# A transformer block on one core: the loop over the middle batches written out, and three counting semaphores removed

### Which function is being tuned?

```python
# attention, on x = layernorm(x); h = 16 heads, dk = 16
q, k, v = proj(Wq), proj(Wk), proj(Wv)
q, k = _rope(q, pos, inv_freq), _rope(k, pos, inv_freq)
scores = einsum('bhqd,bhkd->bhqk', q, k) / sqrt(dk)
weights = softmax(where(causal_mask, -inf, scores))
attn = einsum('bhqk,bhkd->bhqd', weights, v) -> heads joined -> @ Wo.T
# feed-forward, on x = layernorm(x); wg, wu, wd = integers / 127
h = silu(x @ wg.T) * (x @ wu.T)
y = h @ wd.T
# whole
x = x + attention(layernorm(x));  x = x + ffn(layernorm(x))
```

### What does the change do?

The loop of turns 3 to 6 is replaced by the turns one after another, so that every batch number is a Python integer and every wait has a constant value. The increments of `max_due`, `store_due` and `load_due` and the three semaphores are removed. The data operations, their order and the tiles are the same.

```diff
--- before.py
+++ after.py
@@ -40,7 +40,6 @@
 SIL_SLOTS = 3
 SLOTS = 1152
 TURN_AFTER = 5
-LOOP_FROM = 3
 
 
 
@@ -91,13 +90,9 @@
 
 
 
-    least = shift * per + count
-    if isinstance(batch, int):
-        if batch * per + least > 0:
-            eng.wait_ge(sem, batch * per + least)
-    else:
-        assert LOOP_FROM * per + least > 0
-        eng.wait_ge(sem, batch * per + least)
+    value = batch * per + shift * per + count
+    if value > 0:
+        eng.wait_ge(sem, value)
 
 
 def ring_free(eng, sem, uses, banks, batch, shift, k):
@@ -205,7 +200,6 @@
 
         names = """wqkv_in wo_in wg_in wu_in wd_in c_in x_in res_in out_sent parts_sent0 parts_sent1 stack_in0 stack_in1 stack_in2 stack_in3
             m_in0 m_in1 m_in2 m_in3
-            max_due store_due load_due
             ones_col low_most low_sum low_all low_flag
             iden hidden ones_low ones_high half_set vones w_cast w_hi w_lo
             stat1 aggr1 var1 root1 norm1 stat2 aggr2 var2 root2 norm2
@@ -236,13 +230,8 @@
             turn(0)
 
         def turns(eng, turn):
-            for b in range(1, LOOP_FROM):
+            for b in range(1, NB + 2):
                 turn(b)
-            with eng.Fori(LOOP_FROM, NB - 1) as b:
-                turn(b)
-            turn(NB - 1)
-            turn(NB)
-            turn(NB + 1)
 
         @block.sync
         def _(sp):
@@ -262,7 +251,6 @@
 
 
                 wait_for(sp, E["qk_low"], 4, b, d, t + 1)
-                sp.sem_inc(E["store_due"], 1)
 
                 for g in (2 * (t // 2), 2 * (t // 2) + 1):
                     wait_for(sp, E[f"stack_in{g}"], 2 * 16, b, d, 0)
@@ -275,7 +263,6 @@
 
                 for t in (0, 1):
                     wait_for(sp, E[f"parts_sent{t}"], 96, b, d, 48 * (g // 2 + 1))
-                sp.sem_inc(E["load_due"], 1)
                 wait_for(sp, E["t_full"], T_USES, b, d - 1, UNITS * (g + 1))
                 heads = slice(G * (g % 2), G * (g % 2 + 1))
                 for t, dst in ((2 * (g // 2), qs), (2 * (g // 2) + 1, ks)):
@@ -518,7 +505,6 @@
             def row_max(b, d, g, u):
                 use, r, v = max_use(g, u), u // 5, u % 5
                 wait_for(dve, E["s_full"], S_USES, b, d, use + 1)
-                dve.sem_inc(E["max_due"], 1)
 
                 def most(i, j, at):
```

### Where does the old version spend its time?

How to read it: one execution, slowest core, us unless ns; L and a number is a source line. 1 busy time by engine, 2 the same in 40 slices (tenths; PEclk the granted TensorE clock), 3 DMA queues, 4 the chain that set the end, 5 groups by cost and what they waited for, 6 DMA issues and landing times.

```text
span 696.0 us, 13064 instructions
## 1 busy us (share of the span) xinstructions
PE 569.3 (82%) x3842; PEld 361.2 (52%) x3842; DVE 501.0 (72%) x1631; ACT 339.9 (49%) x597; POOL 342.9 (49%) x460
## 2 busy tenths in 40 slices
PE   0633876898989899889989898989988999898585
PEld 0320432374656566556556565646655764555364
DVE  4586686889768987879677977878679857861331
ACT  1212442656546454736645565545464665556241
POOL 4462166437832694257724683259425762333121
PEclk9995798999999999998999899989999999999988
DMA  7046215432161325333433226312451344001000
GB/s 256 30 136 181 77 47 160 114 107 92 47 208 62 97 92 157 90 106 100 122 101 103 91 65 193 95 59 91 136 150 45 95 137 133 22 2 35 28 0 32
DMA packets 54825, 67.76 MB, mean 97 GB/s; under 512 B 3312, under 2 KB 45552, under 8 KB 54768
## 3 DMA queue, kind: packets, MB, share of 16 engines
q1 hardware_dynamic: 52608, 63.19, 30.1%
q10 hardware_dynamic: 2160, 3.93, 1.5%
HBM read 37.49 MB, written 29.36 MB: 96 GB/s over the span
## 4 chain that ended last, share of the span: by engine, by line
PE 53%; DVE 27%; issue 11%; ACT 3%; DMA 2%; POOL 2%; SPq 1%; DVEq 0%; POOLq 0%; ACTq 0%
PE work L665 22%; DVE smax L527 10%; PE pvo L757 8%; PE front L665 8%; PE smax L696 8%; PE sexp L733 4%; DVE row_max L527 3%; DVE x2n L510 2%; DVE st L498 2%; PE work L678 2%; ACT prob L420 2%; DVE xt L510 2%; DMA k_stack<-parts 1%; DVE rope L631 1%; DVE aT_lo L516 1%
## 5 line engine op out<-in xcount | busy, mean ns | idle before, releaser
L527 DVE CUSTOM_DVE_ANT_0 smax<-smax,hide 128x512 f32<-128x512 f32 (+3 forms) x512 | 239.2, 514 | 76.1 <-PE smax L696 67.2
L420 ACT ACTIVATE prob<-sexp 128x512 f32<-128x512 f32 x320 | 178.1, 600 | 155.8 <-PE sexp L733 105.7
L335 POOL TENSOR_SCALAR_AFFINE_SELECT prob<-prob 128x256 f32<-128x256 f32 x256 | 103.9, 414 | 222.1 <-ACT prob L420 217.7
L696 PE MATMUL smax<-k_stack,q_stack 96*128 96x512 bf16 (+3 forms) x512 | 125.6, 320 | 43.1 <-DVE row_max L527 33.9
L733 PE MATMUL sexp<-q_stack,k_stack 98*128 98x512 bf16 (+3 forms) x512 | 122.0, 316 | 7.0 <-ACT prob L420 5.6
L696 PEld LDWEIGHTS smax<-k_stack,q_stack 96*128 96x128 bf16 x512 | 41.0, 101 | 93.7 <-DVE row_max L527 59.8
L757 PE MATMUL pvo<-prob,vaug 128*32 128x512 f32 (+3 forms) x1024 | 78.5, 449 | 1.3 <-ACT prob L420 1.3
L373 POOL TENSOR_TENSOR h_lo<-sil,h_hi 128x512 fp32r<-128x512 f32 x48 | 61.6, 1288 | 30.5 <-ACT h_hi L431 30.4
L733 PEld LDWEIGHTS sexp<-q_stack,k_stack 98*128 98x128 bf16 x512 | 42.4, 101 | 57.1 <-ACT prob L420 26.4
L527 DVE DVE_READ_ACCUMULATOR2_ANT row_max<- 128x1 f32 x512 | 71.5, 140 | 0.0
L757 PEld LDWEIGHTS pvo<-prob,vaug 128*32 128x32 f32 x1024 | 30.8, 112 | 49.6 <-issue 42.7
(11 more groups left out here) (98 smaller groups left out, 1080.9 us busy)
## 6 DMA issues: line engine op xcount, KB each, us to landing
parts<-part SPq DMA_DIRECT2D x32, 384.0 KB, 2.4
q_stack<-parts SPq DMA_DIRECT2D x32, 384.0 KB, 4.5
k_stack<-parts SPq DMA_DIRECT2D x32, 384.0 KB, 5.2
parts<-part SPq DMA_DIRECT2D x32, 256.0 KB, 2.9
xt<-x SPq DMA_DIRECT2D x8, 512.0 KB, 4.2
parts<-part SPq DMA_DIRECT2D x32, 128.0 KB, 2.4
res<-x SPq DMA_DIRECT2D x8, 512.0 KB, 3.9
out<-res SPq DMA_DIRECT2D x8, 512.0 KB, 3.4
```

Source lines behind the costliest of these rows:

```text
L335: pool.affine_select(out=v, in_=v, compare_op=ALU.is_ge, fill=0.0, base=0, pattern=[[0, 2], [1, P]], channel_multiplier=-1).then_inc(E["ma ...
L420: act.activation(prob[:, u, :], sexp[:, k % EXP_BANKS, :], ACT.Exp, scale=DK ** -0.5)\
L527: return dve.tensor_tensor_reduce(out=keys, in0=keys, in1=hide[:, S - n:S], scale=1.0, scalar=BELOW_ALL, op0=ALU.add, op1=ALU.max, accum_o ...
L696: return pe.matmul(bank[:, at:at + P * (i + 1)], qs[0:STACK, h, P * i:P * (i + 1)], ks[0:STACK, h, 0:P * (i + 1)], start=True, stop=True)
```

### How long did it take before?

| | |
|---|---|
| median of 3 runs | 695.93 us (695.51 to 700.06) |
| the profiled execution, its own time | 697.72 us |
| its span | 696.0 us, 13064 instructions |
| TensorE busy (matmul) | 569.3 us, 82% |
| VectorE busy | 501.0 us, 72% |
| ScalarE, GpSimd busy | 339.9 us, 342.9 us |
| chain that ended last | TensorE 53%, VectorE 27%, issue 11%, ScalarE 3% |

### What was expected?

TensorE was busy for 82% of the span, but VectorE's holes at the closings were taken to be on the path. 7 us for the loop and 3 us for the steps made 10 us, 695.9 to about 686 us, range 680 to 691.5.

### Faster or slower?

Run time went down by 2.3%.

The changed kernel took 680.46 us (679.59 to 681.91, 4 runs) against 696.33 us, a ratio of 0.9766 (95% interval 0.9736 to 0.9795), so about 16 us faster. The predicted 686 us was 5.5 us too high; the range of 680 to 691.5 us holds the time by half a microsecond. The runs of one kernel spread over 2 to 10 us, so single microseconds are read from turns in the profiles, and times only with their intervals.

A forecast was written before the change was run, and what follows sets the result against it.

The forecast's parts named there:

- The three holes at the loop's closings: VectorE's chain at the closings of turns 3 to 6: holes of 2.51, 2.42 and 2.35 us go, saving 7.3 us.
- Straight code is no slower in its body than the loop: Turns 3 to 6 written out: body no slower than looped, part of the clock perhaps won back; 7 us for the loop.
- The semaphore steps: Ahead of VectorE's 320 groups of maxima: dropping them saves 0.05 us for some 60 on the chain, 3 us.
- The rival: Four written-out turns: fetching stalls VectorE 1.2 us each, boundary holes remain, nothing gained; within 1% 0.25, slower by over 1% 0.05.

### Why was the prediction right, and what it mis-sized?

The time of 680.5 us lies inside the stated 680 to 691.5 us by half a microsecond, which is less than its runs differ by; the changed kernel timed a second time took 683.5. So that the range held was in part luck: the mechanism was right and one of its two prices far too low.

The change had two parts of about equal worth, and both act through VectorE. First, VectorE's queue ran empty at each of the three closings of the loop, 2.6 to 2.8 us bare, with TensorE waiting behind it. Second, the semaphore step in front of each group of maxima held VectorE back by 0.16 us wherever TensorE's scores came last. With the loop written out and the steps kept the kernel took 691.1 us against 697.4 (ratio 0.9905); without both it took 680.5 against 696.3 and, on another occasion, 683.5 against 698.1. So 6 to 7 us belong to the loop and 7 to 10 to the steps, with intervals of 3 to 4 us.

- *The three holes at the loop's closings go, and 7.3 us with them.* Right. A turn with a closing took 75.4 us, a looped turn without one 73.1: 2.35 us each, 7.0 in all. With the loop in passes of two turns only the turn with the remaining closing took 75.5 us. With VectorE's turns alone written out the kernel took 692.3 us, 1.2 us more than with all engines', and the holes were gone, so it was VectorE's queue and no other. From the branch at a closing to the next pass that queue took 3.6 to 3.75 us in the kernel before, and the other engines' 0.26 to 0.33, and an 8 KB packet of instructions moved inside each hole and one right behind it. The Trainium skill, "Runtime: NRT & Kernel Launch", section "Instruction fetch mechanics", says that a taken branch to code outside the two pages held forces a fetch before execution goes on, and that TensorE holds four times as much as most of the others. The trace agrees: those packets are there at the closings, and with VectorE's turns written out none moves from 298 to 306 us, where the first hole had been. TensorE had no hole with 1081 instructions in a pass and one of 2.24 us with 2159, where two turns stood in one pass. That a packet is VectorE's is inferred from its time, as the view names no engine for it.
- *Straight code is no slower in its body than the loop, and may win back some clock; 7 us in all for the loop.* Right in direction, but the pair it was read from (74.0 us straight, 73.1 looped) says the opposite as it stands. The straight turn contained a product that took 4.35 us instead of 2.86 because the clock fell in it; without that it was 72.5 us against the loop's 73.1. The 0.5 us are put down to the register arithmetic and register waits, 2 us over four turns, which the sum left out; with VectorE alone written out most of them stayed, so they more likely belong to the other engines. By the turns the loop is thus worth 9 us, and by whole runs 6 to 7; the clock may have taken the difference. The mean granted clock of a stretch (0.98 in both turns) did not show this: it matters inside which product the clock falls. Behind a closing it fell as well (0.82 from 305.1 to 323.98 us), but TensorE was busy for only 15.5 of those 18.9 us. From one group of projections on TensorE (start 289.76 us) to a later one (323.98) the kernel before took 2.71 us longer than the kernel after, no more than the hole of 2.78 us itself, so this fall shows no cost of its own.
- *The semaphore steps, 0.05 us for some 60 of 320, 3 us.* This is the term that was mis-sized. The price was taken from the length of a step in the queue (0.02 to 0.06 us; all 64 of VectorE's steps ahead of maxima on the chain are 0.02). What counts is the distance from the scores to the first maximum: 0.18 us with the step, 0.02 without. The chain of waits before passes through 64 such steps, so 60 was a fair count, and 60 times 0.16 is 10 us, an upper bound for these hand-overs, as some of the steps precede other operations. Besides, a step opened gaps of up to 0.19 us between groups of maxima that waited for nothing, 2.8 us over the run; how much of that is on the chain was not taken apart. Measured are 7 to 10 us. In the profiles 0.45 us of it fall into each turn and 2 us ahead of 142 us; the rest is in the drain (the last turns, in which no batch starts) and in the clock, and is not taken apart. How much of it is due to the few steps of SyncE was not tried apart.
- *The rival: straight code stalls VectorE by 1.2 us a turn.* It did not happen, no hole remained at the boundaries either, and the 1.2 us of issue on which it rested were no stall. With the loop written out and the steps kept the chain shows such a piece in every turn (1.19 to 1.21 us), and yet that kernel gained. In the kernel before the four operations on `x2n` (VectorE's normalisation ahead of the feed-forward part) around that piece take 2.99 us as one stretch of VectorE's timeline; in the kernel after, where the chain shows no such piece, they take 2.98 us.

In the profiled spans (696.0 to 677.9, so 18.1 us) the parts add up as follows for the five turns in the middle, 12.65 us: closings 7.0, register waits 2.0, steps 5 times 0.45 = 2.3, one fall of the clock fewer 1.5, together 12.8. Another 2.85 us came before them and 2.6 us after. The 2.6 us are not to be relied on: the second profile of the changed kernel takes 3.4 us longer than the first behind those turns.

The miss of 5.5 us is the steps' term, 4 to 7 us more than the 3 us counted. The loop's 7 us came out at 6 to 7 by whole runs; by the turns the register waits add 2 us to it.

Left open: whether the falls of the clock into dense products follow from the change. They hit one turn of five in the changed kernel's first profile and none in its second, two in the kernel before, one with the steps kept in the loop alone, two or three in the kernels that remove closings only, and all five with two steps. The kernels that remove closings only gained less time than their holes and register waits are worth, and the clock is the likely taker, but the runs don't prove it.

### What carries over to other kernels?

A loop costs where its closing empties a queue that others wait for: look at the timeline of the engine on the critical path at each closing, and write out that engine's program first. Look at every engine again when the body grows, since TensorE got a hole of its own when its pass went from 1081 to 2159 instructions. A step that stands between a wait and the operation it guards costs its whole distance to the operation at every hand-over on the path (here 0.16 us), not its own length (0.02), so put the wait on the operation itself. An "issue" piece on the chain is lost time only if the engine's timeline has a gap there too.

### What did the runs show that was not expected?

- The hole at a closing is not fixed: 2.6 to 2.8 us before, 2.89 us with a body of two turns, and 2.75 us followed by a second one of 1.46 us where only the code ahead of the loop had become shorter. There the third packet of instructions came 2.4 us behind the second and not 4.6, so what arrives when has moved; that it causes the second hole is likely, but was not tried.
- TensorE closed its loop in 0.3 us with 1081 instructions in a pass and in 3.7 us with 2159; VectorE needed 3.5 to 3.75 us with 329 already, and ScalarE 0.3 us with up to 296.
- A second semaphore step ahead of each group costs more per turn than the first: TensorE's waiting for maxima went 84.3 (86.6 in a second profile), 98.8, 118.3 us with none, one and two steps. Between groups that were not waiting for anything one step opens gaps already, 2.8 us in all over the run, and two open 5.8 us.
- A fall of the granted clock to half costs 1.5 us inside a dense product (2.87 to 4.36 us), and no time could be found for one behind a closing, where TensorE waits for VectorE.
